# A decoder block on one core: the products of probabilities and v gathered into one run per attention step

## The edit

`product_v` of one unit, two units behind the exponential, becomes `products_v` of a batch: all sixteen heads in one run, in the first unit of the next step, after the projection and `max_transpose`. There are five buffers of probabilities. One bank, `bank_r`, takes the products; the other, now `bank_t`, takes the transposes of the maxima and of the normalised rows, which leave `bank_n`, and with them go some waits of `max_transpose`. In the feed-forward part the two banks alternate as before. VectorE's `rest_cross` moves from the end of a step to the start of the next, `split_max` goes ahead of `maximum`, and ScalarE copies `attn_oT` before the copy for `parts_x`. The diff, cut to its core:

```diff
-LAG = 2
-PR = 3
+PR = 5
-        bank_r = [psum("bank_r0"), psum("bank_r1")]
+        bank_r, bank_t = psum("bank_r"), psum("bank_t")
+        down_banks = [bank_r, bank_t]
...
-            def product_v(u):
...
+            def products_v(n):
+                if n == 0:
+                    pe.wait_ge(v_one, 2)
+                if n < NB:
+                    pe.wait_ge(v_taken, n // HB + 1)
+                else:
+                    pe.wait_ge(vx_taken, n - NB + 1)
+                if n >= 1:
+                    pe.wait_ge(r_taken, n)
+                for g in range(NU):
+                    u = n * NU + g
                     if n < NB:
+                        pe.wait_ge(exp_done, u + 1)
                     else:
+                        pe.wait_ge(masked, u - NB * NU + 1)
+                    for j in range(GH):
+                        mm = pe.matmul(bank_r[32 * j:32 * j + DH + 1, g * P:(g + 1) * P],
+                                       v_aug[:, n % NB, g * GH + j, :], probs[:, u % PR, j * P:(j + 1) * P],
+                                       start=True, stop=True)
+                    mm.then_inc(pv_done, 1)
...
-                pe.transpose(bank_n[0:2 * NH, 0:P // 2].bitcast(BF16),
+                else:
+                    pe.wait_ge(nmT_taken, n)
+                pe.transpose(bank_t[0:2 * NH, 0:P // 2].bitcast(BF16),
...
                         scores_b(u)
-                    if 0 <= u - LAG < UNITS:
-                        product_v(u - LAG)
...
                     if g == 0:
+                        if 2 <= n <= NA + 1:
...                             (the projection, as before)
                         if 0 <= n + 1 < NA:
-                            if n == FIRST:
-                                pe.wait_ge(nmT_taken, n + 1)
-                            if n - 1 + LEAD_PREP < NB:
-                                pe.wait_ge(rope_done, n + LEAD_PREP)
-                            if 0 <= n - 3 < NB:
-                                pe.wait_ge(vx_taken, n - 2)
-                                pe.wait_ge(restx_done, n - 2)
-                            if n - 1 >= NB + 2:
-                                pe.wait_ge(logits_taken, n - NB - 2)
                             max_transpose(n + 1)
+                        if 1 <= n <= NA:
+                            products_v(n - 1)
...
-                            pe.transpose(bank_n[:, P:2 * P], xn[:, n % 2, :], ident).then_inc(xT_ready, 1)
+                            pe.transpose(bank_t[:, P:2 * P], xn[:, n % 2, :], ident).then_inc(xT_ready, 1)
...             (ScalarE)
                     if g == 3:
                         if 0 <= n - 2 < NB:
-                            hi_cross(n - 2)
+                            v_cross(n - 2)
...                             (attn_oT)
+                        if 0 <= n - 2 < NB:
+                            hi_cross(n - 2)
...             (VectorE)
+                    if g == 3 and 0 <= n + 2 < NA:
+                        split_max(n + 2)
                     if 0 <= u + LEAD_UNITS < UNITS:
                         maximum(u + LEAD_UNITS)
-                    if g == 3 and 0 <= n + 2 < NA:
-                        split_max(n + 2)
-                    if g == 0 and 2 <= n <= NA + 1:
-                        add_residual(n - 2)
+                    if g == 0:
+                        if 2 <= n <= NA + 1:
+                            add_residual(n - 2)
+                        if 0 <= n - 3 < NB:
+                            rest_cross(n - 3)
...
```

More of the change, by code:

```diff
@@ L260, in items_behind @@
             return items[at:at + 1] if at < len(tail_steps) - 1 else items[at:]
-        start_banks = [bank_b[0], bank_b[1], bank_r[0], bank_r[1], bank_b[0], bank_b[1]]
+        start_banks = [bank_b[0], bank_b[1], bank_r, bank_t, bank_b[0], bank_b[1]]
         norm_groups = [slice(0, 1), slice(1, HB), slice(HB, NB)]
@@ L438, in scores_b @@
                 mm.then_inc(sb_ready, 1)
-            def product_v(u):
[L441 to L444, removed]
+            def products_v(n):
[9 more added lines that the diff above has]
+                    u = n * NU + g
                     if n < NB:
-                        pe.wait_ge(v_taken, n // HB + 1)
+                        pe.wait_ge(exp_done, u + 1)
                     else:
[L448 to L459, removed]
+                        pe.wait_ge(masked, u - NB * NU + 1)
[4 more added lines that the diff above has]
+                    mm.then_inc(pv_done, 1)
             def max_transpose(n):
@@ L497, in down @@
                     for c in range(NC):
-                        mm = pe.matmul(bank_r[k % 2][:, bb * P:(bb + 1) * P], hid[:, k % 2, c, bb * P:(bb + 1) * P],
+                        mm = pe.matmul(down_banks[k % 2][:, bb * P:(bb + 1) * P], hid[:, k % 2, c, bb * P:(bb + 1) * P],
                                        w2_sb[:, k % NE, c, :], start=(c == 0), stop=(c == NC - 1))
@@ L523, in _ @@
             pe.wait_ge(rope_done, HB)
-            keep_warm(2, bank_r[1], ident_h[:], causal_h[:].unsqueeze(1).to_broadcast([P, GH, P]))
+            keep_warm(2, bank_r[:], ident_h[:], causal_h[:].unsqueeze(1).to_broadcast([P, GH, P]))
             for u in range(LEAD_UNITS):
@@ L529, in _ @@
                 if u == NU - 1:
-                    keep_warm(5, bank_r[1], ident_h[:], causal_h[:].unsqueeze(1).to_broadcast([P, GH, P]))
+                    keep_warm(5, bank_r[:], ident_h[:], causal_h[:].unsqueeze(1).to_broadcast([P, GH, P]))
                     max_transpose(0)
-                    keep_warm(2, bank_r[1], ident_h[:], causal_h[:].unsqueeze(1).to_broadcast([P, GH, P]))
+                    keep_warm(2, bank_r[:], ident_h[:], causal_h[:].unsqueeze(1).to_broadcast([P, GH, P]))
                 if u == 2 * NU - 1:
-                    keep_warm(6, bank_r[1], ident_h[:], causal_h[:].unsqueeze(1).to_broadcast([P, GH, P]))
+                    keep_warm(6, bank_r[:], ident_h[:], causal_h[:].unsqueeze(1).to_broadcast([P, GH, P]))
             for n in range(FIRST, TAIL):
@@ L541, in _ @@
                         scores_b(u)
-                    if 0 <= u - LAG < UNITS:
-                        product_v(u - LAG)
-                    if g == 0 and 2 <= n <= NA + 1:
[L545 to L549, removed]
-                    if g == 0:
-                        if 0 <= n + 1 < NA:
-                            if n == FIRST:
-                                pe.wait_ge(nmT_taken, n + 1)
-                            if n - 1 + LEAD_PREP < NB:
-                                pe.wait_ge(rope_done, n + LEAD_PREP)
-                            if 0 <= n - 3 < NB:
-                                pe.wait_ge(vx_taken, n - 2)
-                                pe.wait_ge(restx_done, n - 2)
-                            if n - 1 >= NB + 2:
-                                pe.wait_ge(logits_taken, n - NB - 2)
+                    if g == 0:
+                        if 2 <= n <= NA + 1:
+                            pe.wait_ge(oT_taken, n - 1)
+                            if n == 2:
+                                pe.wait_ge(in_proj, 32)
+                            pe.matmul(bank_m[:, 0:P], attn_oT[:], wproj_sb[:] if n - 2 < NB else wxT[:, 3, :],
+                                      start=True, stop=True).then_inc(proj_ready, 1)
+                        if 0 <= n + 1 < NA:
                             max_transpose(n + 1)
+                        if 1 <= n <= NA:
+                            products_v(n - 1)
                     if g == 2:
                         if n + LEAD_PREP < NB:
-                            pe.wait_ge(nmT_taken, n + 2)
+                            if n >= 1:
+                                pe.wait_ge(rope_done, n + LEAD_PREP)
                             project_qk(n + LEAD_PREP, bank_n)
@@ L580, in _ @@
                                 pe.wait_ge(nmT_taken, n + 2)
-                            else:
-                                pe.wait_ge(logits_taken, n - NB - 2)
                             pe.wait_ge(xn_done, n - 1)
-                            pe.transpose(bank_n[:, P:2 * P], xn[:, n % 2, :], ident).then_inc(xT_ready, 1)
+                            pe.transpose(bank_t[:, P:2 * P], xn[:, n % 2, :], ident).then_inc(xT_ready, 1)
                     if g == 3:
[L586 to L590, removed]
                         if 0 <= n - 2 < NB:
                             m = n - 2
+                            if m == 0:
+                                pe.wait_ge(rope_done, NB)
+                            else:
+                                pe.wait_ge(vx_taken, m)
+                                pe.wait_ge(restx_done, m)
                             pe.wait_ge(xT_taken, m + 1)
@@ L599, in _ @@
                             m = n - 2 - NB
-                            if n == NB + 2:
+                            if m == 0:
                                 pe.wait_ge(in_gate, 16)
-                            if m >= 1:
```

(22 more changed lines are left out.)

## The computation

```python
x = x + attn(layernorm(x))                # q, k with rope; softmax(q k' / sqrt(8)) v; projection and bias
x = x + xattn(layernorm(x), ctx, mask)    # q from x, k and v from ctx; causal and padding masks; softmax; Wo
x = x + ffn(layernorm(x))                 # 8 experts of 256 hidden units, silu(x w1) * (x w3), w2;
                                          # the two experts with the largest logits, weighted by their softmax
```

## The kernel as it stood

| | before |
|---|---|
| median time | 210.07 us |
| time of the profiled execution, its span | 211.53 us, 209.8 us |
| TensorE matmul, weight loads, busy | 94%, 71% |
| VectorE, ScalarE, GpSimd busy | 71%, 52%, 44% |
| `product_v`, L456: 512 matmul instructions (8 of a unit, two for each head) | 26.7 us busy, mean 281 ns |
| chain that ended last, by engine | PE 63%, DVE 17%, DMA 8%, issue 4% |
| VectorE busy in 60 to 70 us, in 90 to 100 us | 7.35 us, 8.86 us of 10 |
| TensorE busy in 70 to 100 us, in 110 to 120 us | 10.00, 9.46 us of 10 |

### Profiler output for the unedited kernel

How to read it: one execution, slowest core, us unless ns; L and a number is a source line. 1 busy time by engine, 2 the same in 40 slices (tenths; PEclk the granted TensorE clock), 3 DMA queues, 4 the chain that set the end, 5 groups by cost and what they waited for, 6 DMA issues and landing times.

```text
span 209.8 us, 5141 instructions
## 1 busy us (share of the span) xinstructions
PE 196.4 (94%) x1836; PEld 148.5 (71%) x1836; DVE 149.0 (71%) x442; ACT 108.9 (52%) x232; POOL 91.3 (44%) x144
## 2 busy tenths in 40 slices
PE   6789779999999999999999799999999999999993
PEld 2489446766666766676666457788888888888883
DVE  7788858699787686788888776766557555455554
ACT  8565655777667667567566656422228222323220
POOL 7652352463111224557665664554344443334200
PEclk9999999999999999999999976999999999999999
DMA  4936787654687454766533580000000001000001
GB/s 104 244 60 131 167 195 176 140 117 95 142 153 151 104 126 104 142 155 114 130 103 102 154 257 0 2 0 5 0 0 3 0 0 50 3 0 0 0 3 50
DMA packets 32834, 18.27 MB, mean 87 GB/s; under 512 B 22738, under 2 KB 31130, under 8 KB 32810
## 3 DMA queue, kind: packets, MB, share of 16 engines
q1 hardware_dynamic: 32810, 17.95, 37.2%
HBM read 11.35 MB, written 5.77 MB: 82 GB/s over the span
## 4 chain that ended last, share of the span: by engine, by line
PE 63%; DVE 17%; DMA 8%; issue 4%; POOL 3%; SPq 2%; ACT 1%; DVEq 0%; ACTq 0%
PE bank_r L498 14%; PE bank_r L456 7%; PE bank_a L419 5%; PE bank_b L436 4%; DVE neg_max L804 4%; DMA k_rows<-scratch 4%; PE bank_b L484 4%; PE bank_b L486 4%; PE bank_b L485 4%; PE bank_a L485 3%; PE bank_a L484 3%; PE bank_a L486 3%; PE bank_m L575 3%; PE bank_m L548 2%; DVE xn L794 2%
## 5 line engine op out<-in xcount | busy, mean ns | idle before, releaser
L804 DVE TENSOR_REDUCE neg_max<-bank_a 128x4 f32<-128x512 f32 x64 | 42.8, 677 | 3.6 <-PE bank_a L419 3.5
L734 ACT ACTIVATE probs<-bank_b 128x512 f32<-128x512 f32 x64 | 37.7, 599 | 8.9 <-PE bank_b L436 8.9
L498 PEld LDWEIGHTS bank_r<-w_sb,hid 128*128 128x128 f32 x256 | 30.7, 192 | 1.2
L498 PE MATMUL bank_r<-w_sb,hid 128*128 128x128 f32 x256 | 31.1, 275 | 0.0
L678 ACT ACTIVATE silu_sb<-bank_a 128x512 f32<-128x512 f32 x16 | 9.6, 598 | 35.3 <-PE bank_a L486 35.2
L456 PE MATMUL bank_r<-probs,v_aug 128*9 128x128 f32 x512 | 26.7, 281 | 0.0
L419 PE MATMUL bank_a<-k_rows,q_rows 96*128 96x128 bf16 x256 | 24.7, 220 | 2.0 <-DMA k_rows<-scratch 1.2
L1123 POOL TENSOR_SCALAR_AFFINE_SELECT probs<-probs 128x512 f32<-128x512 f32 x32 | 20.5, 651 | 12.2 <-ACT probs L734 12.0
L436 PE MATMUL bank_b<-q_rows,k_rows 96*128 96x128 bf16 x256 | 25.5, 223 | 0.0
L419 PEld LDWEIGHTS bank_a<-k_rows,q_rows 96*128 96x128 bf16 x256 | 16.3, 98 | 9.0 <-issue 3.0
L436 PEld LDWEIGHTS bank_b<-q_rows,k_rows 96*128 96x128 bf16 x256 | 19.1, 100 | 4.7 <-issue 0.6
(11 more groups left out here) (142 smaller groups left out, 393.7 us busy)
## 6 DMA issues: line engine op xcount, KB each, us to landing
q_rows<-scratch SPq DMA_DIRECT2D x16, 192.0 KB, 3.8
k_rows<-scratch SPq DMA_DIRECT2D x16, 192.0 KB, 3.9
w_sb<-in_L_ffn_w_dram SPq DMA_DIRECT2D x12, 256.0 KB, 3.6
scratch<-parts SPq DMA_DIRECT2D x8, 320.0 KB, 3.4
scratch<-parts_x SPq DMA_DIRECT2D x8, 320.0 KB, 3.7
q_rows<-fresh_rows SPq DMA_DIRECT2D x8, 72.0 KB
ctx_sb<-in_ctx_dram SPq DMA_DIRECT2D x1, 512.0 KB, 4.9
res<-in_x_dram SPq DMA_DIRECT2D x1, 256.0 KB, 3.9
```

The lines of the kernel that those rows point to most:

```text
L498: mm = pe.matmul(bank_r[k % 2][:, bb * P:(bb + 1) * P], hid[:, k % 2, c, bb * P:(bb + 1) * P], w2_sb[:, k % NE, c, :], start=(c == 0), sto ...
L734: act.activation(probs[:, u % PR, :], bank_b[u % 2][:, :], ACT.Exp, scale=SCALE)\
L804: dve.tensor_reduce(neg_max[:, n % 2, g * GH:(g + 1) * GH], bank_a[u % 2][:, :].rearrange("p (h k) -> p h k", h=GH), AX.X, ALU.max, negate ...
```

## On the chip

The kernel now needs 2.6% less time.

| | before | after |
|---|---|---|
| median time | 211.12 us (209.97 to 212.35, 4 runs) | 205.93 us (205.0 to 206.44, 4 runs) |
| ratio, 95% interval | | 0.9741 (0.9688 to 0.9795) |
| profiled execution, its span | 211.53 us, 209.8 us | 206.44 us, 204.7 us |

The change makes the kernel 5.2 us faster.

A forecast was written before the change was run, and what follows sets the result against it. TensorE was taken to set the pace from 60 to 96 us, VectorE and GpSimd's rstd after. Two early steps at 0.4, seven at 0.6 and six at 0.3 save 6.8 us, giving 203.5 us, range 199 to 207.5.

The forecast's parts named there:

- TensorE switches less: Attention steps: four visits to the products, 4 x (0.34 + 0.11) = 1.8 us, become one run of some 1.1 us.
- The size of a step: Steps where TensorE sets the pace, 6.48 us each: one run of products saves 0.6 to 0.7 us a step.
- the seven steps together: The seven steps paced by TensorE, counted at 0.6 us saved in each.
- The late steps: From 96 us on the chain runs over VectorE and GpSimd's rstd; six steps give back 0.3 us each.
- two early steps: The two steps ahead of the seven, counted at 0.4 us saved in each.
- nothing in the feed-forward part: The feed-forward part of the kernel stays as it is.
- The waits that were to shrink: bank_n's waits go and the copy to r_sb hides behind two units of scores; no size given.
- The way to a slower kernel: In eight cross steps the run waits for exponential and mask, adding 9.9 us: about 213 us; chance 0.05 for slower by over 2%.

## Looking back

### Why the prediction was right, and which of its terms were off

**The main cause, as forecast: TensorE switches less.** The prediction said that each of the four visits to the products in a step pays its own fill and burdens the work behind it, and that one run pays once. The measured time fell from 211.12 to 205.93 us (ratio 0.9741), inside the range of 199 to 207.5. A step runs from the transposes of one batch's products to those of the next; the one in which TensorE was never idle in either kernel went from 6.48 to 5.50 us. The pieces add up: four groups of 0.34 us became one run of 0.87 (0.49 less); the transposes of r_sb, the copied products, went from 0.59 to 0.45, two float32 products (the projection and the first product of the next layer) from 0.42 to 0.28 each, and one of two score groups from 0.33 to 0.22 (together 0.53 less). That makes 1.02 us, beside the 0.98 found. With the run cut into its four groups again, everything else as changed, the step was 5.98 us and three of the groups cost 0.34 us again; the whole of that kernel, 206.9 to 211.7 us, varied too much to tell.

The Trainium skill, "TensorEngine Tiling (Array Packing)", section "Tiling Modes", says that a change of the tiling mode drains TensorE, while a change of tile within a mode does not. The trace agrees, if products of 9 columns run in a mode of 32 columns, which it doesn't name: the work of 128 columns behind each change took 0.11 to 0.15 us more, and the transpose of the maxima, on 32 columns, cost 0.04 us between two groups of products.

**The size of a step was too small.** The prediction counted 0.6 us for each of seven steps, with 0.11 us for the work behind a group. It missed that float32 work of 128 columns pays 0.14 to 0.15 us, and that the transpose of the maxima had been a fifth visit, which the change puts right ahead of the run. Measured were 0.74 to 0.98 us in five of these steps.

**But the seven steps together gave 3.52 us, not 4.2,** because two of them got longer. In one of the two, TensorE waited 1.09 us for VectorE's normalised rows, and the step took 6.26 us where it had taken 6.05. In the other it waited for rows of q and k, whose way through memory the prediction left out. A cross batch's parts are written to memory and read back by one queue in program order: a write that lands in 3.9 to 5.4 us, then two reads of 0.6 us to issue, then the next write. In the changed kernel that is a round of 5.3 to 6.7 us. Steps of 6.48 us hid it; steps of 5.50 don't. One write landed in 5.4 us, TensorE stood still for 1.43 us, and that step took 7.08 us. In the changed kernel without two small instructions of VectorE the same write had landed after at most 4.2 us, there was no such wait, and the step took 5.51 us. With the rows made later still, by a write put ahead of the reads, TensorE waited four times from 48 to 96 us and the kernel took 208.2 us.

**The late steps gave less in all than forecast.** The prediction gave six of them 0.3 us each, 1.8 in all, with VectorE as the limit. That size held in the first four, which gave 1.17 us (25.03 to 23.86). The first of these, 5.51 us, is still full of TensorE's work; behind it VectorE sets the pace. The chain of the changed kernel, 30 to 130 us (start us, us, what):

```profile
102.73 0.56 POOL rstd L1057
...
103.32 0.33 DVE xn L792
...
103.89 0.68 DVE neg_max L802
```

From 91 to 115 us it runs over VectorE and GpSimd's steps to rstd alone, and VectorE was busy for 32.12 us of the 34.88 us of six steps. The last three steps lost 0.39 us. TensorE's granted clock falls in them in both kernels, at different places, so they tell little; the first of the three, at full clock, lost 0.62. With VectorE's row maxima taken over 32 keys instead of 128 in the cross steps, the kernel before gained 1.2 us (210.2) and the changed one 3.6 (202.4). But the distance between them in the first four late steps stayed, 1.15 us: with VectorE relieved the chain of the changed kernel lies in the queue of the rows from 70 to 103 us. So the rows stand right behind VectorE as the next limit, and how much of TensorE's saving VectorE alone holds back is open. What relieving both would give was not tried.

**The sum.** The prediction added 0.8 us in two early steps, 4.2 in seven, 1.8 in six and nothing in the feed-forward part to 6.8; the traces have 0.74, 3.52, 0.78 and 0.06, which is 5.10. Taken from 210.07 us, the median of three runs that was known then, 6.8 gives 203.3; the kernel before measured 211.12 with a fourth run, so about 1 us of the distance between 203.5 and 205.93 is its and not the saving's. The seven steps came that near by two errors against each other: a saving that was counted too small, and waits that were counted at nothing.

**The waits that were to shrink.** The prediction also named the waits of bank_n and the time for the copy to r_sb, without a number. Not they but an order on another engine turned out to matter: with the run alone in the old kernel the run took the same 0.87 us, but the projection waited for ScalarE, which copied the attention's transposed output behind a copy of 0.59 us. The step was 5.97 us and the kernel took 208.5 us. The change swaps the two copies, and in it the projection takes 0.28 us instead of 0.49; the swap alone was not run.

**The way to a slower kernel didn't come about.** The run was feared to wait for exponentials and masks. In the changed trace it waited for neither, if narrowly: in a late step the last group's mask ended at 106.43 us and the run began at 106.54.

### What to carry to other kernels

Count on TensorE not only what the small products take, but also what the work right behind each visit takes beyond its usual time; gather products of few columns, and small transposes of the same kind, into one visit. Before adding up the saving over all steps, look for whatever has a period of its own just below the present step, such as a queue that waits for a landing before it issues the next transfer: the steps can't stay below it for long. When a group of work moves away, look at what it was hiding on the other engines.

### What the runs showed that was not expected

TensorE's granted clock falls towards half, its 1.2 GHz level, for some microseconds near the end of the attentions in most executions, and not at all in others of the same kernel. In the profiled execution of the kernel before it was 0.78 of full speed from 120 to 125 us and 0.54 from 125 to 130, after 5 us (115 to 120) in which TensorE was busy for 4.46 us. In 13 runs of that kernel on one chip the one whose mean clock was 1.0 took 209.85 us, and the seven at 0.984 took 211.14 to 211.69. A difference of one or two microseconds between two kernels here is read from the steps ahead of this stretch, not from the whole.

VectorE's normalisation of 128x128 took 0.34 us when GpSimd was idle (at 66.74 us), and 0.65 us when a mask of GpSimd began 0.07 us before it; this is the timeline of the changed kernel:

```profile
103.25 1.23 POOL L1124 TENSOR_SCALAR_AFFINE_SELECT probs<-probs 128x512 f32<-128x512 f32 x2
103.32 0.65 DVE L792 TENSOR_SCALAR xn<-res,mv,rstd 128x128 f32<-128x128 f32 x1 [0.35 <-POOL rstd L1057]
```

The mean of the normalisation rose from 414 ns in the kernel before to 464 in the changed one. No run took the masks away, so it isn't shown that they are the cause. The Trainium skill, "SBUF — State Buffer", section "Who interferes with whom", describes a pair of ports that GpSimd and some of VectorE's instructions hold by turns for a whole instruction; the longer row agrees with that in its direction.
